# A graph layer and a mixture of experts in one kernel: the row scatters and gathers of a group issued eight in a row

## The chip, the core and the metric

The kernel runs on one core of a Trainium2 chip, in one launch. The metric is the device time of that launch in microseconds. The core has five engines with an instruction queue each: TensorE (PE in the profile, with PEld for its weight loads), VectorE (DVE), ScalarE (ACT), GpSimd (POOL) and SyncE (SP). They run independently of each other and meet only at semaphores. DMA transfers are issued from a queue of SP, ACT or POOL and tell a semaphore when they have landed.

## What is computed

The input is x, 128 blocks of 128 tokens with 128 features, and one 128 x 128 adjacency matrix for each block. Cut to what matters:

```python
x = x + gnn(layernorm(x), adj)      # per block: agg = eps*x + adj @ x ; h = agg @ W1 + b1 (512 wide)
                                    # h = silu(rmsnorm(h)) ; out = h @ W2 + b2
u = layernorm(x)
logits = u @ gate_w + gate_b        # 16 experts
top_v, top_i = top_k(logits, 2) ; w = softmax(top_v)
expert(e, u) = relu(u @ w1[e] + b1[e]) @ w2[e] + b2[e]     # 128 -> 256 -> 128
moe = sum over the 2 chosen experts of w * expert(top_i, u)
x = x + layernorm(u + moe) * gamma + beta
```

All of it is in float32. There are 16384 tokens, so 32768 pairs of a token and an expert.

## The kernel before, in words

The work has three stages, which overlap at their ends.

**Stage 1, the graph layer and the dispatch.** The 128 blocks are worked through in 32 groups of 4 blocks. A software pipeline of steps t holds several groups at once: step t loads group t+7, normalises group t+3, multiplies group t through W1, and writes out the routing of group t-3. For the routing, ACT writes the normalised rows of a group twice into the buffer `rows` (lines 758 to 773), one copy for each chosen expert; DVE works out the expert and the slot of each copy (lines 1034 to 1109, the last is `slot_i`, line 1102); ACT puts the tanh of the gate into the rows (line 800, semaphore `tanh_done`). Then POOL scatters the 8 times 128 rows of the group into the HBM tensor `dispatched`, where each expert has its own list (lines 484 to 497): 8 indirect DMAs for a group, one for each of the 4 blocks and each of the 2 choices. `rows` is a ring of three buffers (`RING`), and ACT waits at line 765 until the scatters of the group three before have landed, before it writes the same buffer again.

**Stage 2, the experts.** The lists are cut into tiles of 256 rows, 143 tiles at most (`NT`), by a table that DVE makes at the end of stage 1. The function `tile_step` of each engine handles a tile: SP loads its rows (`tin`) and its expert's weights (`wts`) some four tiles ahead and stores the result (`tout`) into the HBM tensor `results`; PE transposes (line 654), multiplies into the hidden layer (665) and out of it (680); ACT applies the relu (825); DVE copies the transposed tile (1221) and scales the result (1243, semaphore `t_out`). SP loads the first 12 tiles out of the lists of the first 22 groups; from the 16th tile on (`all_dispatched`) it has waited for all scatters.

**Stage 3, the way back.** POOL gathers the two results of each token of a group out of `results`: again 8 indirect DMAs of 128 rows for a group (lines 505 to 520), into a ring of nine buffers (`RINGM`), semaphores `moe_in`. DVE adds the two and takes their moments (`add_up`, line 1294, and `moments`), ACT normalises, DVE weighs, adds and hands over to SP, which stores `out`. From the 50th tile on (`MIX_FROM` is 49) every four tile steps hold one such turn (`post_step`), in program order on DVE and ACT; 23 turns (`MIXED`) lie among the tiles, the others behind the last one.

POOL's order in stage 3 is fixed: groups 0 to 31. Ahead of groups 0, 2, 4, 6, 9, 12, 15, 18, 21 and 24 it waits on `t_out` for the tiles that can hold rows of the coming groups (line 507); ahead of group 24 (`ALONE`) that is all of them. Ahead of every fourth group it waits for the places, from group 9 on for its ring buffer (line 511).

What the change touches are the waits of POOL for its own transfers. `BURST` is 4. Within a group, ahead of the fifth of the eight DMAs, POOL waits until the first four have landed: at line 493 for the scatters, and at line 517 for the gathers of the groups before the 25th. Ahead of each of the groups 1 to 23 of the gathers it waits besides until the whole group before has landed (line 513). Between two groups of scatters there is no such wait; they wait for `slot_done` and `tanh_done` of their group.

Of the kernel before, what the change touches and what calls it, by code (L numbers as in the profile page):

```python
# [6 lines left out]
GB = 4  # L7
# [5 lines left out]
TOPK = 2  # L13
# [7 lines left out]
RING = 3  # L21
# [13 lines left out]
ALONE = MIXED + 1  # L35
RINGM = 9
# [1 line left out]
PG = 4  # L38
PLACES_AT = (EARLY, 44, 52, 64, 76, 88, 100)
ROOM_M = 6  # L40
BURST = 4
NQ = NS * E
WROW = F + FC
LN_EPS = 1e-5
# [3 lines left out]
def gnn_moe(nc, x, adj_t, eps, w1, b1, rms_w, w2, b2, gate_w, gate_b, w_exp, w2_exp, b2_exp, gamma, beta, out):  # L48
# [9 lines left out]
    with ctx:  # L58
# [6 lines left out]
        def ring_of(name, n):  # L65
            return [sem(f"{name}{k}") for k in range(n)]
# [174 lines left out]
        scattered = ring_of("scattered", RING)  # L241
# [34 lines left out]
        moe_in = ring_of("moe_in", RINGM)  # L276
# [11 lines left out]
        def count(i, n, per=1, each=RING):  # L288
            return per * n if i is None else i * (per * each) + per * n

        def has(i, g, n=NG):
            return i is not None or 0 <= g < n

        def pipeline(eng, step, first, lead, turns, last, each=RING):
            for t in range(first, lead):
                step(None, t)
            if turns:
                with eng.Fori(0, turns) as i:
                    for k in range(each):
                        step(i, lead + k)  # L300
            for t in range(lead + turns * each, last):
                step(None, t)
# [7 lines left out]
        def moe_of(g):  # L310
            k = g % RINGM
            part, k = (room, k) if k < ROOM_M else (more_room, k - ROOM_M)
            n = GB * TOPK * D
            return part[:, k * n:(k + 1) * n].rearrange("p (j c d) -> p j c d", j=GB, c=TOPK)
# [21 lines left out]
        def _(sp):  # L336
# [36 lines left out]
            def places_of(entries, at, hi, lo=0):  # L373
                _, got = nc.values_load_multi_w_load_instructions(
                    entries[0:1, bass.ds(at, 1), lo:hi].rearrange("p t q -> p (t q)"),
                    engines=[mybir.EngineType.SP], min_val=0, max_val=E * CAP,
                    skip_runtime_bounds_check_because="the table holds rows of the tile list alone")
                return got
# [33 lines left out]
            for n in range(EARLY):  # L412
                if n >= RING2:
                    sp.wait_ge(t_out, n - RING2 + 1)
                tile_load(n, *places_of(first_table, n, 2))
            sp.wait_ge(pad_done, 1)
            _, starts = nc.values_load_multi_w_load_instructions(
                pad_row[0:1, 0:E // 2], engines=[mybir.EngineType.SP], min_val=0, max_val=E * CAP)
            for r in starts:
# [34 lines left out]
        @block.gpsimd  # L454
        def _(pool):
            nc.gpsimd.memset(ident[:], 0.0).then_inc(ini, 1)
            nc.gpsimd.memset(ln_eps[:], LN_EPS).then_inc(made, 1)
            nc.gpsimd.memset(ln_eps4[:], 4 * LN_EPS).then_inc(made, 1)
            nc.gpsimd.memset(ones_f[:], 1.0).then_inc(made, 1)
            pool.wait_ge(ini, 1)  # L460
            nc.gpsimd.affine_select(out=ident[:], in_=ident[:], compare_op=ALU.not_equal, fill=1.0, base=0,
                                    pattern=[[-1, P]], channel_multiplier=1).then_inc(made, 1)
            nc.gpsimd.memset(ones_b[:], 1.0).then_inc(made, 1)

            nc.gpsimd.memset(before[:], 0.0).then_inc(ini2, 1)
            nc.gpsimd.memset(rows[:], 0.0).then_inc(ini2, 1)
            nc.gpsimd.memset(pad[:], 0.0).then_inc(ini2, 1)
            nc.gpsimd.memset(carry[:, RING - 1], 0.0).then_inc(made2, 1)
            nc.gpsimd.iota(iota_e[:], pattern=[[1, E]], base=0, channel_multiplier=0).then_inc(made2, 1)
            nc.gpsimd.iota(base_i[:], pattern=[[CAP, E]], base=0, channel_multiplier=0).then_inc(made2, 1)  # L470
            nc.gpsimd.iota(above_i[:], pattern=[[CAP, E]], base=CAP, channel_multiplier=0).then_inc(made2, 1)
            nc.gpsimd.memset(tout[:], 0.0).then_inc(made2, 1)
            nc.gpsimd.iota(iota_ti[:], pattern=[[P, 2]], base=0, channel_multiplier=1).then_inc(made2, 1)
            pool.wait_ge(ini2, 3)
            nc.gpsimd.affine_select(out=before[:], in_=before[:], compare_op=ALU.is_gt, fill=-1.0, base=0,
                                    pattern=[[1, P]], channel_multiplier=-1).then_inc(made2, 1)
            for values, full, back in ((cap_t[:], CAP_T, (1 - E) * CAP_T), (jump[:, 1], 1, 1 - E)):
                nc.gpsimd.memset(values[:, :, 0:E - 1], float(full)).then_inc(made2, 1)
                nc.gpsimd.memset(values[:, 0:NS - 1, E - 1:E], float(back)).then_inc(made2, 1)
                nc.gpsimd.memset(values[:, NS - 1:NS, E - 1:E], float(full)).then_inc(made2, 1)  # L480
            nc.gpsimd.memset(hot[:], 0.0).then_inc(made2, 1)
            pool.wait_ge(made2, N_MADE2)

            def step(i, t):
                g = t - 3
                if has(i, g):
                    k = g % RING
                    pool.wait_ge(slot_done, count(i, g + 1))
                    pool.wait_ge(tanh_done, count(i, g + 1))
                    pool.nop(nofuse=True)  # L490
                    for n in range(GB * TOPK):
                        if n and n % BURST == 0:
                            pool.wait_ge(scattered[k], count(i, g // RING, 16 * GB * TOPK, 1) + 16 * n)
                            pool.nop(nofuse=True)
                        nc.gpsimd.indirect_dma_start(  # L495
                            dispatched, bass.IndirectOffsetOnAxis(slot_i[:, k, n:n + 1], 0),
                            rows[:, k, n // TOPK, n % TOPK, :], None).then_inc(scattered[k], 16)

            pipeline(pool, step, *P1)

            pool.wait_ge(x1_done, NG)
            pool.wait_ge(need_done, 2)
            _, needs = nc.values_load_multi_w_load_instructions(
                need[0:1, :], engines=[mybir.EngineType.Pool], min_val=FIRST, max_val=NT + LAG)
            for g in range(NG):
                if g == 0 or g in SEGS or g == ALONE:
                    pool.wait_ge(t_out, needs[len([c for c in SEGS if c <= g or g == ALONE])])
                if g % PG == 0:
                    pool.wait_ge(place_done, g // PG + 1)
                if g >= RINGM:  # L510
                    pool.wait_ge(p_n, g - RINGM + 1)
                if 1 <= g < ALONE:
                    pool.wait_ge(moe_in[(g - 1) % RINGM], 16 * GB * TOPK * ((g - 1) // RINGM + 1))
                pool.nop(nofuse=True)
                for n in range(GB * TOPK):
                    if g < ALONE and n and n % BURST == 0:
                        pool.wait_ge(moe_in[g % RINGM], 16 * (GB * TOPK * (g // RINGM) + n))
                    nc.gpsimd.indirect_dma_start(  # L518
                        moe_of(g)[:, n // TOPK, n % TOPK, :], None, results,
                        bass.IndirectOffsetOnAxis(place[:, g, n:n + 1], 0)).then_inc(moe_in[g % RINGM], 16)  # L520
# [201 lines left out]
        def _(act):  # L722
# [111 lines left out]
            for t in range(2, 7):  # L834
                tile_step(None, t)
            act.wait_ge(pad_done, 1)
            _, starts = nc.values_load_multi_w_load_instructions(
                pad_row[0:1, E // 2:E], engines=[mybir.EngineType.Activation], min_val=0, max_val=E * CAP)
            for t in range(7, 11):
# [535 lines left out]
```

## Time and profile before

| | |
|---|---|
| median of 3 runs | 972.52 us (968.66 to 974.22) |
| the profiled execution, its own time | 970.88 us |
| its span, first to last instruction | 969.0 us |
| PE busy | 774.2 us (80%) |
| DVE busy | 599.0 us (62%) |
| ACT busy | 551.6 us (57%) |
| POOL busy | 508.1 us (52%) |
| scatters, line 495 | 256 issues, mean 975 ns |
| gathers, line 518 | 184 + 72 issues, mean 985 and 980 ns |
| mean granted TensorE clock | 0.904 of full speed |

The page counts an engine as busy while one of its instructions runs; for an indirect DMA that is the time in which POOL makes the transfer ready, not the transfer itself. In a row of the timeline the bracket at the end is the idle time of the engine before the instruction and what ended it; "issue" means that nothing which the profile shows ended it. A row of the waits has the total time, the number of waits and the longest one.

### The profile page before, as it was taken

The numbers are of one execution on the slowest core, as the hardware profiler recorded it, in microseconds if no ns is written. First come the engines' busy times: TensorE is split into PE (matmuls) and PEld (weight loads), VectorE is DVE, ScalarE is ACT, GpSimd is POOL, SyncE is SP. The second block draws the span as 40 slices with busy tenths as digits, with TensorE's granted clock in tenths as the row PEclk, the third lists the DMA queues.
The fourth block names the chain that finished last, engine by engine and source line by source line (L and its number), as shares of the span: only waits on it lengthen the run. The fifth ranks groups of instructions, "written<-read, shape, count | busy, mean of one in ns | idle before, by whom it ended". The sixth has DMA issues, their size and how long they took to land. (4 is left out here: it accounts for less than half of the span.)

```text
span 969.0 us, 15762 instructions
## 1 busy us (share of the span) xinstructions
PE 774.2 (80%) x3649; PEld 509.3 (53%) x3650; DVE 599.0 (62%) x2164; ACT 551.6 (57%) x1123; POOL 508.1 (52%) x539
## 2 busy tenths in 40 slices
PE   4999999999999799858789999999977878872000
PEld 3455555555555455436567777777755656652000
DVE  2677887777777677746566666767645444443233
ACT  2799999999999978852123334454433333323121
POOL 2015666666666656666003555545555555547774
PEclk9999999999999999977799999999988888877555
DMA  5454444444444311143656777777866656653222
GB/s 153 149 179 143 149 153 143 148 148 149 149 146 148 136 37 46 46 111 104 175 138 171 187 181 194 208 212 203 219 168 166 169 152 172 170 138 116 73 81 79
DMA packets 136676, 140.76 MB, mean 145 GB/s; under 512 B 18323, under 2 KB 112291, under 8 KB 136358
## 3 DMA queue, kind: packets, MB, share of 16 engines
q1 hardware_dynamic: 117750, 102.67, 35.6%
q0 software_dynamic: 16384, 34.11, 12.7%
q10 hardware_dynamic: 2480, 3.34, 1.1%
q14 instruction: 46, 0.38, 0.1%
q8 instruction: 16, 0.26, 0.1%
HBM read 74.57 MB, written 65.49 MB: 145 GB/s over the span
## 5 line engine op out<-in xcount | busy, mean ns | idle before, releaser
L495 POOL DMA_INDIRECT dispatched<-rows,slot_i x256 | 249.5, 975 | 205.4 <-issue 130.3
L518 POOL DMA_INDIRECT work<-results,place x184 | 181.3, 985 | 194.8 <-issue 71.2
L825 ACT ACTIVATE hid<-bank,wts 128x256 f32<-128x256 f32 x286 | 120.0, 471 | 282.3 <-PE bank L665 282.2
L665 PE MATMUL bank<-tut,wts 128*128 128x256 f32 x572 | 165.5, 416 | 44.9 <-DVE tut L1221 39.6
L680 PE MATMUL bank<-w_all,hid 128*128 x1144 | 176.3, 300 | 0.0
L1243 DVE SCALAR_TENSOR_TENSOR tout<-bank,gate,tin 128x128 f32<-128x128 f32 x274 | 83.5, 347 | 128.7 <-PE bank L680 126.2
L680 PEld LDWEIGHTS bank<-w_all,hid 128*128 128x128 f32 x1144 | 148.2, 202 | 18.5 <-issue 2.9
L665 PEld LDWEIGHTS bank<-tut,wts 128*128 128x128 f32 x572 | 107.2, 209 | 59.5 <-DVE tut L1221 43.2
L544 PE MATMUL bank<-agg,w_sb 128*128 128x512 f32 x256 | 124.5, 609 | 0.0
L559 PE MATMUL bank<-work,w_sb 128*128 128x512 f32 x256 | 118.0, 604 | 3.8 <-ACT work L810 3.8
L518 POOL DMA_INDIRECT rows<-results,place x72 | 70.5, 980 | 50.6 <-issue 26.9
L1117 DVE SCALAR_TENSOR_TENSOR work<-bank,b_sb,rms_b 128x512 f32<-128x512 f32 x128 | 87.7, 743 | 7.9 <-PE bank L544 7.5
L810 ACT ACTIVATE work<-work,rms_sb 128x512 f32<-128x512 f32 x128 | 84.6, 711 | 0.4
L559 PEld LDWEIGHTS bank<-work,w_sb 128*128 128x128 f32 x256 | 47.9, 193 | 69.0 <-issue 50.7
L769 ACT ACTIVATE rows<-xs,nb,rs 128x256 f32<-128x256 f32 x128 | 66.3, 590 | 24.6 <-DMA dispatched<-rows,slot_i 17.6
L544 PEld LDWEIGHTS bank<-agg,w_sb 128*128 128x128 f32 x256 | 46.8, 193 | 46.9 <-issue 46.9
L654 PE MATMUL bank<-ident,tin 128*128 128x128 f32 x286 | 59.4, 292 | 14.4 <-DMA tin<-dispatched 12.9
L1221 DVE COPY tut<-bank 128x256 f32<-128x256 f32 x143 | 59.6, 417 | 14.4 <-PE bank L654 14.1
L1294 DVE TENSOR_TENSOR work<-work 128x512 f32<-128x512 f32 x23 | 15.9, 691 | 67.2 <-DMA work<-results,place 67.2
L786 ACT ACTIVATE xn<-xs,nb,rs 128x128 f32<-128x128 f32 x128 | 52.4, 484 | 4.7 <-DVE nb L1017 4.7
L1006 DVE BATCH_NORM_STATS2 bn<-xs 128x6 f32<-128x256 f32 x128 | 48.5, 421 | 9.9 <-DMA xs<-in_x 6.5
L654 PEld LDWEIGHTS bank<-ident,tin 128*128 128x128 f32 x286 | 35.9, 149 | 20.5 <-DMA tin<-dispatched 16.0
(190 smaller groups left out, 1029.7 us busy)
## 6 DMA issues: line engine op xcount, KB each, us to landing
tin<-dispatched SPq DMA_DIRECT2D x143, 132.0 KB, 2.8
wts<-in_w_exp SPq DMA_DIRECT2D x143, 129.0 KB, 2.8
results<-tout SPq DMA_DIRECT2D x26, 704.0 KB, 3.1
results<-tout SPq DMA_DIRECT2D x137, 128.0 KB, 2.0
xs<-in_x SPq DMA_DIRECT2D x32, 256.0 KB, 2.8
adj_sb<-in_adj_t SPq DMA_DIRECT2D x32, 256.0 KB, 3.2
out<-agg SPq DMA_DIRECT2D x32, 256.0 KB, 2.6
dispatched<-rows,slot_i POOLq DMA_INDIRECT x256, 2.4
```

Source lines behind the costliest of these rows:

```text
L495: nc.gpsimd.indirect_dma_start(dispatched, bass.IndirectOffsetOnAxis(slot_i[:, k, n:n + 1], 0), rows[:, k, n // TOPK, n % TOPK, :], None). ...
L518: nc.gpsimd.indirect_dma_start(moe_of(g)[:, n // TOPK, n % TOPK, :], None, results, bass.IndirectOffsetOnAxis(place[:, g, n:n + 1], 0)).th ...
L544: nc.tensor.matmul(h_ps[c][:, :], w1_sb[:, c * P:(c + 1) * P], agg[:, t % RING], start=True, stop=True).then_inc(h_done, 1)
L559: last = nc.tensor.matmul(out_ps[:, :], w2_sb[:, c, :], work[:, g % RING, c, :], start=(c == 0), stop=(c == HC - 1))
L654: last = nc.tensor.transpose(tut_ps[n % 2][:, a * P:(a + 1) * P], tin[:, k, a, 0:D], ident[:])
L665: last = nc.tensor.matmul(hid_ps[n % 2][:, c * TILE:(c + 1) * TILE], wts[:, k, c * P:(c + 1) * P], tut[:, n % 2, :], start=True, stop=True)
L680: last = nc.tensor.matmul(exp_ps[n % 2][:, a * D:(a + 1) * D], hid[:, n % 2, c, a * P:(a + 1) * P], w2_all[:, c, bass.ds(e, D)], start=Fal ...
L769: last = nc.scalar.activation(rows[:, k, j, :, 0:D], xs[:, bass.ds(count(i, g, GB) + j, 1), :].broadcast_to([P, TOPK, D]), ACT.Identity, b ...
L810: nc.scalar.activation(z, z, ACT.Silu, scale=rms_sb[:, c:c + 1]).then_inc(s_done, 1)
L825: last = nc.scalar.activation(hid[:, n % 2, c, :], hid_ps[n % 2][:, c * TILE:(c + 1) * TILE], ACT.Relu, bias=wts[:, k, F + c:F + c + 1], s ...
L1117: nc.vector.scalar_tensor_tensor(out=work[:, k, c, :], in0=h_ps[c][:, :], scalar=b1_sb[:, c:c + 1], in1=rms_b[:, k], op0=ALU.add, op1=ALU. ...
L1243: last = nc.vector.scalar_tensor_tensor(out=into[:, k, a, :], in0=exp_ps[n % 2][:, a * D:(a + 1) * D], scalar=gate[:, n % 2, a:a + 1], in1 ...
```

## The change

The middle waits go, in the scatters for all 32 groups and in the gathers for groups 0 to 23, and with each wait in the scatters one `nop` on POOL; the constant goes too. Line 513 stays, and so do the waits ahead of a group.

```diff
@@ -38,7 +38,6 @@
 PG = 4
 PLACES_AT = (EARLY, 44, 52, 64, 76, 88, 100)
 ROOM_M = 6
-BURST = 4
 NQ = NS * E
 WROW = F + FC
 LN_EPS = 1e-5
@@ -489,9 +488,6 @@
                     pool.wait_ge(tanh_done, count(i, g + 1))
                     pool.nop(nofuse=True)
                     for n in range(GB * TOPK):
-                        if n and n % BURST == 0:
-                            pool.wait_ge(scattered[k], count(i, g // RING, 16 * GB * TOPK, 1) + 16 * n)
-                            pool.nop(nofuse=True)
                         nc.gpsimd.indirect_dma_start(
                             dispatched, bass.IndirectOffsetOnAxis(slot_i[:, k, n:n + 1], 0),
                             rows[:, k, n // TOPK, n % TOPK, :], None).then_inc(scattered[k], 16)
@@ -513,8 +509,6 @@
                     pool.wait_ge(moe_in[(g - 1) % RINGM], 16 * GB * TOPK * ((g - 1) // RINGM + 1))
                 pool.nop(nofuse=True)
                 for n in range(GB * TOPK):
-                    if g < ALONE and n and n % BURST == 0:
-                        pool.wait_ge(moe_in[g % RINGM], 16 * (GB * TOPK * (g // RINGM) + n))
                     nc.gpsimd.indirect_dma_start(
                         moe_of(g)[:, n // TOPK, n % TOPK, :], None, results,
                         bass.IndirectOffsetOnAxis(place[:, g, n:n + 1], 0)).then_inc(moe_in[g % RINGM], 16)
```

## Rows read from the trace of the kernel before

**Rows 1.** The page: the span, and POOL's busy tenths in 40 slices.
```profile
span 969.0 us, 15762 instructions
POOL 2015666666666656666003555545555555547774
```

**Rows 2.** Waits by engine, whole span: total us, times, longest.
```profile
POOL dispatched L495 <- DMA dispatched<-rows,slot_i: 72.3, 32, 3.6
...
POOL work L518 <- DMA work<-results,place: 62.9, 25, 3.3
```

**Rows 3.** Timeline of POOL, stage 1: start us, us, instruction, idle before.
```profile
162.20 0.96 POOL L495 DMA_INDIRECT dispatched<-rows,slot_i  x1 [2.08 <-DMA dispatched<-rows,slot_i]
...
167.24 1.41 POOL L495 DMA_INDIRECT dispatched<-rows,slot_i  x1 [0.30 <-issue]
168.96 0.95 POOL L495 DMA_INDIRECT dispatched<-rows,slot_i  x1 [0.30 <-issue]
...
174.58 0.96 POOL L495 DMA_INDIRECT dispatched<-rows,slot_i  x1 [2.15 <-DMA dispatched<-rows,slot_i]
```

**Rows 4.** Timeline of DVE, stage 1: the slots of groups 0, 6 and 22.
```profile
62.32 0.17 DVE L1102 CAST slot_i<-slot_f 128x8 int32<-128x8 f32 x1
...
133.31 0.21 DVE L1102 CAST slot_i<-slot_f 128x8 int32<-128x8 f32 x1
...
327.60 0.17 DVE L1102 CAST slot_i<-slot_f 128x8 int32<-128x8 f32 x1
```

**Rows 5.** Waits of ACT from 119 to 330 us.
```profile
ACT rows L769 <- DMA dispatched<-rows,slot_i: 11.6, 18, 1.1
```

**Rows 6.** Timeline, end of stage 1: POOL, DVE, ACT and PE.
```profile
421.25 0.96 POOL L495 DMA_INDIRECT dispatched<-rows,slot_i  x1 [3.29 <-DMA dispatched<-rows,slot_i]
...
422.94 0.15 DVE L1017 SCALAR_TENSOR_TENSOR nb<-bn,rs 128x4 f32<-128x4 f32 x1
...
427.42 2.07 ACT L769 ACTIVATE rows<-xs,nb,rs 128x256 f32<-128x256 f32 x4 [6.07 <-DMA dispatched<-rows,slot_i]
...
429.54 1.12 PE L593 MATMUL bank<-ident,rows 128*128 128x128 f32 x4 [6.23 <-ACT rows L769]
```

**Rows 7.** Windows: PE, PEld, DVE, ACT, POOL busy, PEclk, DMA share, GB/s.
```profile
425.00:450.00 25.00, 15.89 (x62) 12.11 (x63) 7.24 (x40) 7.62 (x16) 16.27 (x17) 0.53 0.21 63
```

**Rows 8.** Timeline of POOL, stage 3: starts of groups 0, 10 (and its middle), 11.
```profile
516.55 0.98 POOL L518 DMA_INDIRECT work<-results,place  x1 [54.22 <-DVE tout L1243]
...
671.57 0.94 POOL L518 DMA_INDIRECT work<-results,place  x1 [3.25 <-issue]
...
679.23 0.94 POOL L518 DMA_INDIRECT work<-results,place  x1 [2.64 <-DMA work<-results,place]
...
687.34 0.94 POOL L518 DMA_INDIRECT work<-results,place  x1 [3.41 <-issue]
```

**Rows 9.** Timeline of POOL, stage 3: starts of groups 12 and 24, last gather.
```profile
703.33 0.94 POOL L518 DMA_INDIRECT work<-results,place  x1 [3.17 <-DMA work<-results,place]
...
876.91 0.94 POOL L518 DMA_INDIRECT rows<-results,place  x1 [0.30 <-issue]
...
958.54 0.94 POOL L518 DMA_INDIRECT work<-results,place  x1 [0.30 <-issue]
```

**Rows 10.** Line 518 alone: issue time ns, minimum, median, maximum.
```profile
L518 POOL DMA_INDIRECT work<-results,place x184: 938/944/1411, 516.5 to 958.5; - x184
```

**Rows 11.** Timeline of DVE: add_up of groups 0, 11 and 22; last tile.
```profile
587.18 0.68 DVE L1294 TENSOR_TENSOR work<-work 128x512 f32<-128x512 f32 x1
...
702.48 0.69 DVE L1294 TENSOR_TENSOR work<-work 128x512 f32<-128x512 f32 x1 [1.40 <-DMA work<-results,place]
...
864.44 0.69 DVE L1294 TENSOR_TENSOR work<-work 128x512 f32<-128x512 f32 x1 [3.96 <-DMA work<-results,place]
...
879.18 0.61 DVE L1243 SCALAR_TENSOR_TENSOR tout<-bank,gate,tin 128x128 f32<-128x128 f32 x2 [0.61 <-PE bank L680]
```

**Rows 12.** Windows of two stretches of stage 3, columns as in rows 7.
```profile
516.50:687.30 170.80, 162.55 (x986) 124.44 (x987) 111.13 (x354) 72.20 (x179) 87.54 (x88) 1.00 0.74 197
703.30:876.90 173.60, 135.57 (x710) 103.11 (x711) 82.38 (x267) 59.52 (x153) 92.51 (x96) 0.85 0.60 161
```

**Rows 13.** Waits of PE from 520 to 590 us.
```profile
PE bank L654 <- DMA tin<-dispatched: 2.9, 9, 0.5
```

## The prediction, made before the changed kernel was run

> **What bounds the kernel now.** The page's shares mislead: POOL is busy for little more than half of the span [rows 1], yet from 516.55 us to the end it sets the time. I read first POOL's waits [rows 2]: all 32 groups of scatters wait once for landed transfers, 72.3 us in all, and the gathers wait for theirs as well. Then I read its timeline at three places.
>
> In stage 1 a group of scatters takes eight issues, each 0.96 us and 0.30 us apart, one of them stretched to 1.41, and one wait of some 2.1 us in the middle; the next group then follows after the usual 0.30 us, so POOL has no slack [rows 3]. The slots of DVE show what that does: the first six steps take (133.31 - 62.32) / 6 = 11.83 us each, the next sixteen (327.60 - 133.31) / 16 = 12.14 us [rows 4]. What passes the delay on is ACT, which waits for its `rows` buffer in 18 steps [rows 5].
>
> In stage 3 POOL starts group 0 at 516.55 us, released by a tile, and group 24 at 876.91 us after only 0.30 us of idleness [rows 8, 9]. So the wait for all tiles ahead of group 24 does not hold it; its own pace does. From 516.55 to 687.34 us that pace is 170.79 / 11 = 15.53 us a group, from 703.33 to 876.91 us it is 173.58 / 12 = 14.47 us [rows 8, 9]. Meanwhile DVE's turns come every (702.48 - 1.40 - 587.18) / 11 = 10.35 us until they meet the gathers, and every (864.44 - 702.48) / 11 = 14.72 us after that, when `add_up` waits for landings [rows 11]. The tiles stand behind `add_up` in DVE's queue, so they slow with it: the granted clock falls to a mean of 0.85 and PE is busy for 135.57 of 173.6 us, against 1.00 and 162.55 of 170.8 us before [rows 12].
>
> **The change, part by part.** Each sum starts from the profiled execution, 970.88 us with a span of 969.0 us; it is 1.6 us under the median of the runs shown.
>
> *Scatters, steady part.* A group becomes eight issues at 0.96 + 0.30 us, 10.1 us, with the stretched one 10.5 us [rows 3]. That is under the step's own 11.83 us [rows 4], so POOL waits for each group's tanh again, as it does at the start, and ACT for no scatter. The gain is 16 steps times 0.31 us = 5.0 us. Bounds: nothing, and the whole of ACT's waiting, 11.6 us [rows 5]; I take the pace of the undelayed steps, since it comes from the same program in the same run.
>
> *Scatters, end of stage 1.* ACT writes the last group's rows at 427.42 us after waiting 6.07 us for the scatters of group 28, and PE waits 6.23 us behind it [rows 6]. This group's middle wait was 3.29 us [rows 6], that of the group before it the usual 2.1, and POOL ran from the one into the other. Without both the landing comes some (3.29 - 0.30) + (2.10 - 0.30) = 4.8 us earlier. Next late is DVE's `nb` at 422.94 + 0.15 = 423.09 us [rows 6], so the gain is 427.42 - 423.09 = 4.3 us. PE's granted clock has a mean of 0.53 over the next 25 us, so it lies almost throughout at the lower of its levels, 1.2 of 2.4 GHz, after PE has idled [rows 6, 7]. At full clock its 15.89 us of work would take up to 7.9 us less, but there remains an idle stretch before it, so I count nothing for the clock and keep 7.9 us for the range. The lower bound is 3.0 us, the group's own wait alone. The sixteenth tile waits for all scatters too, but the table and SP's stores stand before it; I take nothing.
>
> Stage 3 then starts 5.0 + 4.3 = 9.3 us earlier, at 507.2 us, as its release by a tile moves with stage 1.
>
> *Gathers, groups 0 to 23.* In the first eleven groups the middle waits lie between 2.20 and 3.15 us and add up to 28.5 us (one is the 2.64 us of group 10 [rows 8]). What is left in their place is the 0.30 us between two issues, so a group loses 28.5 / 11 - 0.30 = 2.29 us and takes 15.53 - 2.29 = 13.24 us. I use this pace for all 24 groups, because the tiles will keep the traffic of the first stretch, 197 GB/s instead of 161 [rows 12]. Is the eighth gather's landing later than the fourth's was? The trace has no eight in a row with tiles beside them. The nearest row is the end of stage 3, where 64 gathers go out without a wait and the last, issued at 958.54 us [rows 9], has landed when `add_up` runs 2.6 us later: no backlog, without the tiles' traffic. So I take zero; at worst everything saved comes back there, 2.29 us a group.
>
> The issue itself could suffer. The rows have a median of 944 ns and a maximum of 1411 ns over 184 gathers [rows 10], among the same DVE work as will lie beside them, so I keep the means that stand in the paces. With every issue at the maximum instead of some 0.98 us, a group would take 13.24 + 8 x 0.43 = 16.7 us, more than now. The Trainium skill, "SBUF — State Buffer", section "SBUF: two separate sides", has a rule for such stretches: GpSimd cannot write a transfer's descriptors while a VectorE instruction holds their shared port in certain fast modes. The rows show a stretch in a few issues only, which fits the rule but not a sum made by it.
>
> 24 groups take 317.8 us instead of 360.4, so POOL reaches group 24 at 507.2 + 317.8 = 825.0 us.
>
> *The tiles.* They must not be later than that. Undelayed, the turn of group 22 stands at 587.18 - 9.3 + 22 x 10.35 = 805.6 us. Its gathers land at 507.2 + 23 x 13.24 - 0.85 = 810.9 us (group 11 landed 0.85 us before group 12 started [rows 9, 11]), so only the last turns wait at all. The last tile ends 15.3 us after that turn [rows 11], at 826.2 us. Group 24 started 2.9 us before the last tile ended [rows 9, 11], which gives 823.3 us for the wait that stays: POOL decides, by 2 us.
>
> *The end.* From group 24 on nothing changes: 969.0 - 876.91 = 92.1 us. The span is 825.0 + 92.1 = 917.1 us and the time 919.0 us; as a sum, 970.88 - 5.0 - 4.3 - 42.6.
>
> **The rivals.**
> *The wait moves to the group wait.* With tiles beside them the eight queue up, and line 513 ends later by part of what was saved. For it: the group waits are already 3.2 and 3.4 us where the end's landing takes 2.6. Against it: issues 1.25 us apart did not queue at the end [rows 9]. If gathers are served only every 1.5 us, four more cost 1.0 us a group: 919 + 24 = 943 us. If everything comes back, 970.88 - 9.3 = 962 us.
>
> *More than the sum.* If landings stay as cheap as in the slow stretch, whose twelve middle waits lie between 1.79 and 3.00 us with a mean of 2.07, a group takes 14.47 - 1.77 = 12.7 us, and the undelayed tiles decide: 805.6 + 15.3 - 2.9 = 818 us at group 24, 912 us in all. With the clock's 7.9 us it is 904 us.
>
> *Slower: tile loads come late.* Gathers in a longer row take DMA time from `tin`, PE waits at line 654, and DVE's `t_out` holds POOL at group 24. Some 121 tiles end between 516.55 and 879.8 us [rows 8, 11], 3.0 us each; undelayed ones take 10.35 / 4 = 2.59 us. It decides from 3.08 us on (9.3 us more over 121 tiles), so from 0.49 us of waiting per tile. The rows show 2.9 us over some 27 tiles, 0.11 each [rows 13]. With 0.6 us per tile: 507.2 + 121 x 3.19 - 2.9 + 92.1 + 1.9 = 984 us. The Trainium skill, "DMA: Bandwidth & Descriptors", section "Queues, rings and completion order", says that each DMA engine takes turns between its queues packet by packet; a longer row would then delay a tile load by a packet at each turn and no further. The row fits that, but does not show it.
>
> *Slower: stretched issues.* If DVE's denser work stretched every gather to 1.41 us [rows 10], 24 groups would cost 24 x 3.4 us more than forecast, 1002 us. Against it stands the median.
>
> *It does nothing.* Rows 2 show that the waits taken out are real, so only an unseen limit behind them would give 971 us.
>
> **How the numbers follow.** About 0.5%, 5 us, is what a measurement of this kernel can tell from no change. Forecast (919) 0.62; partly given back (943) 0.13; wholly (962) 0.04; more than the sum (904 to 912) 0.15; no change 0.02; slower by late tile loads 0.03, by stretched issues 0.01. Faster takes the first four: 0.94; same 0.02; slower 0.04. From 903 to 943 us the range holds the forecast, the better case and the half given back, 0.90 before the errors of their terms.
>
> **What would show it.** Right: no scatter and no `add_up` among the tiles waits for a landing; steps of 11.83 us throughout stage 1; groups of gathers every 13.2 us; the clock at 1.00 through the tiles; group 24 near 825 us, with 92 us behind it. Wrong: group waits well over 3.4 us (the wait moved), more than 0.11 us of `tin` waiting per tile, or a group 24 that waits for `t_out` by more than a few us (the tiles decide).

## The result, and the profile after

The changed kernel takes 916.18 us (median of 9 runs, 912.86 to 918.15) against 970.97 us for the kernel before (10 runs): a ratio of 0.9436, 95% interval 0.9416 to 0.9456. The forecast was 919 us, the range 903 to 943. The profiled execution has a span of 914.2 us. The changed file is one line shorter up to the scatters, four lines from there to the gathers and six after them, so line 495 is now 491, 518 is 512, 769 is 763, 1102 is 1096, 1243 is 1237 and 1294 is 1288.

The page of the changed kernel: the span, POOL's busy tenths and the granted TensorE clock in 40 slices.

```profile
span 914.2 us, 15730 instructions
...
POOL 2006666666666664667500556555655665567774
PEclk9999999999999989997888999999999999986555
```

POOL is busy for nearly as long as before, 503.7 us against 508.1, in less time; its count of profiled instructions is unchanged. The clock's nines now reach to the last tiles.

Timeline of POOL in the changed kernel, stage 1: one group of scatters and the start of the next (start us, duration us, in brackets the idle time before).

```profile
165.05 0.96 POOL L491 DMA_INDIRECT dispatched<-rows,slot_i  x1 [2.05 <-issue]
...
170.10 0.96 POOL L491 DMA_INDIRECT dispatched<-rows,slot_i  x1 [0.30 <-issue]
...
173.89 0.96 POOL L491 DMA_INDIRECT dispatched<-rows,slot_i  x1 [0.30 <-issue]
176.93 0.95 POOL L491 DMA_INDIRECT dispatched<-rows,slot_i  x1 [2.08 <-issue]
```

Eight issues take 9.8 us, and the idle time has moved to the head of the group, where POOL waits for the next group instead of its own landings; a row of [rows 3] has it in the middle. The rows name no releaser, but ACT's tanh for the group (line 794) ends some 0.8 us before each of the two starts, at 164.29 and at 176.16 us.

Timeline of DVE, the slots of groups 0, 6 and 22, as in [rows 4].

```profile
64.46 0.17 DVE L1096 CAST slot_i<-slot_f 128x8 int32<-128x8 f32 x1
...
135.63 0.17 DVE L1096 CAST slot_i<-slot_f 128x8 int32<-128x8 f32 x1
...
325.44 0.17 DVE L1096 CAST slot_i<-slot_f 128x8 int32<-128x8 f32 x1
```

A step takes 11.86 us throughout: (135.63 - 64.46) / 6 and (325.44 - 135.63) / 16. Between 85 and 330 us ACT no longer waits for a scatter at all; before, it did in 18 steps [rows 5].

Timelines of ACT and PE at the end of stage 1, then two windows (PE, PEld, DVE, ACT, POOL busy, PEclk, DMA share, GB/s), which answer to [rows 6, 7].

```profile
421.52 2.07 ACT L763 ACTIVATE rows<-xs,nb,rs 128x256 f32<-128x256 f32 x4 [2.41 <-DMA dispatched<-rows,slot_i]
...
423.64 1.12 PE L587 MATMUL bank<-ident,rows 128*128 128x128 f32 x4 [2.56 <-ACT rows L763]
```

```profile
422.50:440.00 17.50, 11.85 (x44) 8.92 (x45) 4.96 (x32) 5.80 (x13) 13.23 (x15) 0.51 0.22 70
440.00:447.50 7.50, 7.50 (x51) 5.98 (x51) 6.14 (x26) 2.52 (x6) 5.67 (x7) 1.00 0.51 129
```

PE still idles and its granted clock still falls to the lower level (1.2 of 2.4 GHz), but it is back at full after some 17 us.

Timeline of POOL in stage 3: starts of groups 0, 11 and 12, the middle of group 11, the start of group 24 and the last gather, as in [rows 8, 9].

```profile
507.69 0.98 POOL L512 DMA_INDIRECT work<-results,place  x1 [58.53 <-DVE tout L1237]
...
653.14 0.94 POOL L512 DMA_INDIRECT work<-results,place  x1 [3.77 <-issue]
...
658.47 0.94 POOL L512 DMA_INDIRECT work<-results,place  x1 [0.30 <-issue]
...
666.30 0.94 POOL L512 DMA_INDIRECT work<-results,place  x1 [3.14 <-DMA work<-results,place]
...
822.74 0.94 POOL L512 DMA_INDIRECT rows<-results,place  x1 [0.30 <-issue]
...
903.80 0.94 POOL L512 DMA_INDIRECT work<-results,place  x1 [0.30 <-issue]
```

The first eleven groups come every (653.14 - 507.69) / 11 = 13.22 us, all 24 in 315.05 us or 13.13 us each. Behind group 24 come 914.2 - 822.74 = 91.5 us, before 92.1.

Timeline of DVE, `add_up` of groups 0, 11 and 22 and the last tile, and then the windows of stage 3 up to group 24, which answer to [rows 11, 12].

```profile
578.76 0.68 DVE L1288 TENSOR_TENSOR work<-work 128x512 f32<-128x512 f32 x1
...
692.16 0.68 DVE L1288 TENSOR_TENSOR work<-work 128x512 f32<-128x512 f32 x1
...
811.83 0.69 DVE L1288 TENSOR_TENSOR work<-work 128x512 f32<-128x512 f32 x1 [4.26 <-DMA work<-results,place]
...
826.26 0.61 DVE L1237 SCALAR_TENSOR_TENSOR tout<-bank,gate,tin 128x128 f32<-128x128 f32 x2 [0.62 <-PE bank L674]
```

```profile
507.70:653.10 145.40, 138.50 (x838) 106.06 (x839) 94.60 (x300) 59.32 (x146) 86.83 (x88) 1.00 0.76 202
653.10:822.70 169.60, 157.20 (x942) 120.59 (x941) 108.22 (x353) 79.37 (x204) 101.58 (x104) 0.98 0.78 211
```

Only the turns of groups 21 and 22 wait for a landing among the tiles, 2.72 and 4.26 us, where the turns from group 11 on did before. The second stretch now runs like the first, with PE busy for 93% of it at a clock of 0.98, where it was 78% at 0.85.

### The profile page after: what moved, and what is told of

Read it like the earlier page. It is cut to its first block and busy times, and to the rows that moved or that the text cites. A ratio compares the mean times of both kernels' runs of the same rounds, so it can differ in the third digit from the quotient of the medians.

```text
span 914.2 us, 15730 instructions
## 1 busy us (share of the span) xinstructions
PE 758.3 (83%) x3649; PEld 500.3 (55%) x3650; DVE 597.0 (65%) x2164; ACT 551.3 (60%) x1123; POOL 503.7 (55%) x539
## 5 line engine op out<-in xcount | busy, mean ns | idle before, releaser
L491 POOL DMA_INDIRECT dispatched<-rows,slot_i x256 | 245.6, 959 | 196.2 <-issue 185.9
L512 POOL DMA_INDIRECT work<-results,place x184 | 179.1, 974 | 165.3 <-issue 76.2
L674 PE MATMUL bank<-w_all,hid 128*128 x1144 | 169.8, 293 | 0.0
L659 PE MATMUL bank<-tut,wts 128*128 128x256 f32 x572 | 154.3, 394 | 12.7 <-DVE tut L1215 7.2
L674 PEld LDWEIGHTS bank<-w_all,hid 128*128 128x128 f32 x1144 | 142.1, 195 | 17.7 <-issue 1.1
L659 PEld LDWEIGHTS bank<-tut,wts 128*128 128x128 f32 x572 | 101.4, 198 | 23.5 <-DVE tut L1215 8.4
L1215 DVE COPY tut<-bank 128x256 f32<-128x256 f32 x143 | 59.5, 417 | 10.7 <-PE bank L648 10.3
L848 ACT ACTIVATE adj_sb<-work,nb,rs 128x128 f32<-128x128 f32 x92 | 39.4, 486 | 11.2 <-issue 6.2
```

The costliest lines, as they stand in the source:

```text
L491: nc.gpsimd.indirect_dma_start(dispatched, bass.IndirectOffsetOnAxis(slot_i[:, k, n:n + 1], 0), rows[:, k, n // TOPK, n % TOPK, :], None). ...
L512: nc.gpsimd.indirect_dma_start(moe_of(g)[:, n // TOPK, n % TOPK, :], None, results, bass.IndirectOffsetOnAxis(place[:, g, n:n + 1], 0)).th ...
L659: last = nc.tensor.matmul(hid_ps[n % 2][:, c * TILE:(c + 1) * TILE], wts[:, k, c * P:(c + 1) * P], tut[:, n % 2, :], start=True, stop=True)
L674: last = nc.tensor.matmul(exp_ps[n % 2][:, a * D:(a + 1) * D], hid[:, n % 2, c, a * P:(a + 1) * P], w2_all[:, c, bass.ds(e, D)], start=Fal ...
```

## The experiments

Theory: POOL's wait for a transfer that it has just issued costs the latency that is left of that transfer, and it sets the time wherever POOL has no slack: in stage 1 against the step of the other engines, in stage 3 always. The rivals were that the wait would move to the next one (the gathers are served more slowly than they are issued), that the tile loads suffer, and that the tiles decide before POOL does. Each ratio is against the kernel before, run on the same chip.

**Each half of the change alone.** The scatters' wait taken out of the kernel before:

```diff
-                        if n and n % BURST == 0:
-                            pool.wait_ge(scattered[k], count(i, g // RING, 16 * GB * TOPK, 1) + 16 * n)
-                            pool.nop(nofuse=True)
```

> The scatters' middle waits go, the gathers keep theirs. Theory (POOL's own pace sets the time in stage 3, and stage 1 only moves its start): stage 3 starts some 9 to 11 us earlier and then runs as in the kernel before, groups 15.5 and later 14.5 us apart; 962 us against 971. Rival (an earlier stage 1 is swallowed by a later wait, the table or the tiles): 971 us. Rival (the gain of the whole change came mostly from stage 1 and the clock): 940 us or less.

Measured: 954.23 us, ratio 0.9894 (0.9848 to 0.994). The kernel before took 966.67 us beside it, so it is the ratio that counts: 10 us of 971, with 6 to 15 in the interval, or 961 us where 962 was expected. And the gathers' wait taken out of the kernel before:

```diff
-                    if g < ALONE and n and n % BURST == 0:
-                        pool.wait_ge(moe_in[g % RINGM], 16 * (GB * TOPK * (g // RINGM) + n))
```

> The gathers' middle waits go, the scatters keep theirs. Theory: stage 1 as before, stage 3 starts at about 516.5 us and its groups come every 13.2 us, so group 24 starts 45 us earlier than before, at about 832 us; 925 us against 971 before and 916 with both. The two parts add up: 971 - 9 - 45. Rival (the parts do not add, since the tiles decide once the gathers are fast): 916 us, as with both.

Measured: 924.63 us, ratio 0.9568 (0.953 to 0.9605), so 42 us of 971. POOL's timelines, each with the start of group 0 and, for the first kernel, that of group 24:

```profile
504.59 0.98 POOL L515 DMA_INDIRECT work<-results,place  x1 [58.56 <-DVE tout L1240]
...
859.95 0.95 POOL L515 DMA_INDIRECT rows<-results,place  x1 [0.30 <-issue]
```

```profile
515.85 0.98 POOL L516 DMA_INDIRECT work<-results,place  x1 [50.69 <-DVE tout L1241]
```

The scatters move the start of stage 3 by 11 to 12 us and leave its groups at 355.36 / 24 = 14.8 us; the gathers leave the start at 515.85 us, and group 24 follows at 830.41 us, 13.1 us a group. The parts add up within their intervals: 10.3 + 41.9 = 52 us, against 1 - 0.9436 of 971, or 55 us, for both. The rivals of a swallowed stage 1 and of parts that do not add are out.

**The wait that stays, taken away and moved.** Line 513 of the kernel before, which the change kept:

```diff
-                if 1 <= g < ALONE:
-                    pool.wait_ge(moe_in[(g - 1) % RINGM], 16 * GB * TOPK * ((g - 1) // RINGM + 1))
```

> The changed kernel without the wait for the landed group ahead of groups 1 to 23 of the gathers. Theory (the landing latency, not a queue, is what a wait costs): a group takes 10.4 us where nothing else holds POOL, add_up never waits among the tiles, and the wait for all tiles ahead of group 24 decides: it ends some 8 us earlier than now, at about 815 us; 908 us against 916. Rival (the gathers are served more slowly than they are issued): groups still come every 13 us or so, 916 us. Rival (more gathers in flight make the tile loads late): more than 0.5 us of waiting for tin per tile, 920 us or more.

Measured: 906.1 us, ratio 0.9379 (0.9345 to 0.9412), just below the changed kernel's interval. POOL's timeline, the starts of groups 21 and 24, and PE's waits from 506 to 818 us:

```profile
736.92 0.94 POOL L510 DMA_INDIRECT work<-results,place  x1 [9.18 <-DVE tout L1235]
...
812.65 0.94 POOL L510 DMA_INDIRECT rows<-results,place  x1 [44.29 <-DVE tout L1235]
```

```profile
PE bank L646 <- DMA tin<-dispatched: 8.3, 19, 1.1
```

POOL is through with group 23 some 44 us before the tiles, which now decide by the wait for all tiles. Where no tile holds POOL, groups follow each other at about 10.4 us. That alone does not rule out a queue of landings, since POOL waits for none here; but `add_up` waits for no landing among the tiles, and the next run looks at the landings themselves. The tile loads are hardly late, 8.3 us over 312 us of tiles, against 2.9 over 70 us before [rows 13]. Then the same wait, moved into the middle of the next group:

```diff
-                if 1 <= g < ALONE:
-                    pool.wait_ge(moe_in[(g - 1) % RINGM], 16 * GB * TOPK * ((g - 1) // RINGM + 1))
...
                 for n in range(GB * TOPK):
+                    if n == 4 and 1 <= g < ALONE:
+                        pool.wait_ge(moe_in[(g - 1) % RINGM], 16 * GB * TOPK * ((g - 1) // RINGM + 1))
```

> As many waits as the changed kernel has, but each one four issues later: the wait for the landed group g-1 stands ahead of the fifth gather of group g. Theory (a wait costs what is left of the latest landing when it is reached, and nothing by itself): after four more issues, 5 us, the group has landed, so no wait is seen in the middle of a group; 908 us, as with no group wait at all. Rival (what costs is the wait instruction and its refill, wherever it stands): 916 us.

Measured: 905.48 us, ratio 0.9378 (0.9344 to 0.9412), the same as without it. POOL's timeline, the fourth and the fifth gather of group 3, with the wait between them:

```profile
539.63 0.94 POOL L512 DMA_INDIRECT work<-results,place  x1 [0.30 <-issue]
540.88 0.94 POOL L512 DMA_INDIRECT work<-results,place  x1 [0.30 <-issue]
```

The idle time ahead of the fifth gather is 0.30 or 0.31 us in every group. As many waits, and they cost nothing where the group had four more issues' time to land. So nothing queues up behind the eight gathers, and it is the latency of the newest transfer that a wait costs, not the wait.

**The wait for all tiles.** With the group wait gone too, group 24 waits for no more than its segment's tiles:

```diff
-                if g == 0 or g in SEGS or g == ALONE:
-                    pool.wait_ge(t_out, needs[len([c for c in SEGS if c <= g or g == ALONE])])
+                if g == 0 or g in SEGS:
+                    pool.wait_ge(t_out, needs[len([c for c in SEGS if c <= g])])
...
-                if 1 <= g < ALONE:
-                    pool.wait_ge(moe_in[(g - 1) % RINGM], 16 * GB * TOPK * ((g - 1) // RINGM + 1))
```

> As without the group wait, and group 24 waits for no more tiles than its segment needs; only groups 25 and 29 wait for the tiles of theirs, the latter for all. Theory (with the landing waits gone, the wait for all tiles ahead of group 24 is what holds POOL, 44 us of idleness there): groups 24 to 28 go out among the tiles, only 29 to 31 after the last one, so the last gather is issued five groups of 10.3 us earlier, at about 843 us; 906 - 51 = 855 us, or up to 865 us if the turns of DVE and ACT left for after the tiles need more than 4 us each. Rival (the end is bound by DVE's and ACT's turns, not by the gathers): more than 885 us.

Measured: 865.98 us, ratio 0.8949 (0.8919 to 0.8978), the fastest of all, and 1 us beyond the slow end of what was expected. POOL's timeline, the starts of groups 25 and 29 and the last gather:

```profile
781.48 0.94 POOL L510 DMA_INDIRECT rows<-results,place  x1 [3.36 <-DVE tout L1235]
...
822.61 1.06 POOL L510 DMA_INDIRECT work<-results,place  x1 [0.30 <-issue]
...
854.60 0.95 POOL L510 DMA_INDIRECT work<-results,place  x1 [0.30 <-issue]
```

The last gather goes out 12 us later than the 843 us expected, since POOL reaches group 29 only at 822.61 us by its own pace, after the tiles' end at 818.0 us (on the way the tiles had held it ahead of groups 21 and 25), and issues more slowly than 10.3 us a group behind it. The last turns are held by the gathers again. The same edit alone, with the group wait kept, is the control:

```diff
-                if g == 0 or g in SEGS or g == ALONE:
-                    pool.wait_ge(t_out, needs[len([c for c in SEGS if c <= g or g == ALONE])])
+                if g == 0 or g in SEGS:
+                    pool.wait_ge(t_out, needs[len([c for c in SEGS if c <= g])])
```

> The changed kernel with its wait for the landed group kept, but group 24 waits for no more tiles than its segment needs. Theory (in the changed kernel POOL reaches group 24 just as the tiles end, held by its own pace): no change, 914 to 917 us; group 29 waits for no tile either. Rival (the wait for all tiles holds POOL in the changed kernel as it does without the group wait): 10 us less or more than that, 906 us or under.

Measured: 914.92 us, ratio 0.9458 (0.9412 to 0.9504): no change, as expected. POOL's timeline, the start of group 24:

```profile
820.62 0.94 POOL L512 DMA_INDIRECT rows<-results,place  x1 [0.30 <-issue]
```

In the changed kernel the wait for all tiles holds nothing.

**The price of a wait, in stage 3 and in stage 1.** Two more middle waits than the kernel before had in each group of gathers, none in the scatters:

```diff
                 for n in range(GB * TOPK):
+                    if g < ALONE and n and n % 2 == 0:
+                        pool.wait_ge(moe_in[g % RINGM], 16 * (GB * TOPK * (g // RINGM) + n))
```

> The changed kernel with a wait for the landed gathers ahead of the third, fifth and seventh of each group before the 25th, three middle waits where there was one. Theory (each wait costs the landing left over, 1.8 us in slowed stretches to 2.3 us in fast ones, and the sum stands on POOL's path): a group takes 13.2 + 3 x 1.8 to 2.3 = 18.6 to 20.1 us, and group 24 starts at 950 to 990 us; 1045 to 1085 us. Rival (part of a landing is queueing, which shrinks with fewer gathers in flight): under 1020 us.

Measured: 1043.55 us, ratio 1.0779 (1.0749 to 1.0809), 1.5 us beyond the fast end of what was expected and far from the rival's 1020 us. POOL's timeline, group 7 and the start of group 8:

```profile
640.99 0.94 POOL L514 DMA_INDIRECT rows<-results,place  x1 [3.67 <-DMA rows<-results,place]
...
645.79 0.94 POOL L514 DMA_INDIRECT rows<-results,place  x1 [2.61 <-DMA rows<-results,place]
...
650.71 0.94 POOL L514 DMA_INDIRECT rows<-results,place  x1 [2.45 <-DMA rows<-results,place]
...
655.03 0.94 POOL L514 DMA_INDIRECT rows<-results,place  x1 [2.14 <-DMA rows<-results,place]
...
659.57 0.94 POOL L514 DMA_INDIRECT rows<-results,place  x1 [2.34 <-issue]
```

Each middle wait takes 2.1 to 2.6 us here, and 2.34 us in the mean of all 72, which is 2.04 us beside the 0.30 that remains without one. Group 24 starts at 950.04 us instead of 822.74: 127 us, or 1.77 us for each wait. The rest came back at the group waits, which fell from a mean of 3.2 us to 2.5. So the rival may hold in a small part, but two things changed at once, and no run separates them: fewer gathers stand in a row ahead of each wait, and the traffic is lighter, 148 GB/s between 506 and 950 us. And two middle waits in the scatters of the changed kernel:

```diff
                     for n in range(GB * TOPK):
+                        if n in (3, 6):
+                            pool.wait_ge(scattered[k], count(i, g // RING, 16 * GB * TOPK, 1) + 16 * n)
+                            pool.nop(nofuse=True)
```

> The changed kernel with two middle waits in each group of scatters, ahead of the fourth and the seventh, where the kernel before had one. Theory (POOL against a step of 11.86 us: nothing is lost until its group takes longer than that): a group takes some 13.9 us, POOL paces stage 1 from the first steps on, a stall of the other engines halfway is swallowed, and the last rows are written 50 to 60 us later; 965 to 980 us. Rival (each wait costs the same): twice what one cost, about 940 us.

Measured: 989.32 us, ratio 1.0219 (1.0184 to 1.0254). Timeline of POOL, starts of groups 1 and 31 of the scatters and group 0 of the gathers:

```profile
84.65 1.31 POOL L494 DMA_INDIRECT dispatched<-rows,slot_i  x1 [0.30 <-issue]
...
520.56 0.96 POOL L494 DMA_INDIRECT dispatched<-rows,slot_i  x1 [0.30 <-issue]
...
580.82 0.98 POOL L515 DMA_INDIRECT work<-results,place  x1 [45.42 <-DVE tout L1240]
```

Stage 1 follows POOL at (520.56 - 84.65) / 30 = 14.5 us a group, and stage 3 starts 73 us later than in the changed kernel. The price is that of a threshold, not of a wait: the first wait cost 10 to 13 us in all (the scatters alone, and the kernel with only the gathers' waits taken out, ratio 0.9568, against the changed one), the second over 60. The time came 9 us beyond the slow end of what was expected: the 64 waits take 2.45 us in the mean and not 2.1, so a group takes 14.5 us and not 13.9, which makes some 19 us over 30 groups.

## Why the prediction was right

**POOL's own pace sets stage 3.** Right. Forecast 13.24 us a group and group 24 at 825.0 us; measured 13.13 and 822.74. That POOL and not the tiles decides there, by 2 us in the forecast, is shown by the control: without the wait for all tiles nothing changes. That the margin is small is shown as well, since without the group wait the tiles took over after 10 us of gain. My 2 us rested on a wrong reading, though: in the kernel before, the wait for all tiles did not hold group 24, so its 2.9 us ahead of the last tile's end were no time of release. In the kernel without the group wait it does hold it, and group 24 starts 5.05 us ahead of that end (812.65 against 817.70 us). By this the tiles would have released group 24 of the changed kernel at 821.8 us, only 0.9 us before POOL came.

**No price for eight in a row.** Right, and it was the open term. The group waits ahead of groups 1 to 11 are 2.7 to 3.8 us, 3.19 us in the mean; before, the mean was 3.14 us (two of them in [rows 8]). With the wait in the middle of the next group, the eight have landed within four more issues in every group, beside the tiles.

**Issues not stretched.** Right. The median of an issue is 944 ns as before [rows 10]:

```profile
L512 POOL DMA_INDIRECT work<-results,place x184: 938/944/1368, 507.7 to 903.8; - x184
```

**Scatters, steady part, 5.0 us.** From the slots of group 0 to those of group 22 it was 265.28 us [rows 4] and is 260.98: 4.3 us instead of 5.0, as a step takes 11.86 and not 11.83 us.

**Scatters, end of stage 1, 4.3 us.** Right in its place, slightly oversized. From the slots of group 22 to ACT's last rows it was 99.82 us [rows 4, 6] and is 96.08, so 3.7 us. The scatter lands still later than DVE's `nb`, which I had named as next: ACT's wait of 2.41 us ends with the landing, not with `nb`. Behind that, up to the start of stage 3, another 3.0 us went (89.13 us before, 86.17 now). I had counted nothing there and kept the clock's 7.9 us for the range; the stretch at the lower level now ends at 440 us, where before its mean was 0.53 over the 25 us up to 450 [rows 7]. But these 3.0 us are not shown to come from the change, by the clock or otherwise: the kernel with only the gathers' waits taken out still has the scatters' waits, and it takes 85.18 us there, less than the changed kernel. Their cause stays open.

Stage 3 starts 8.9 us earlier on the profile's time, where 9.3 was forecast. Measured from the slots of group 0, which come 2.1 us later in this execution, it is 11.0 us; against the kernel with only the gathers' waits taken out it is 8.5 us by the same measure (451.69 and 443.23 us).

**The tail, 92.1 us.** Right, 91.5. So the forecast of the span was 2.9 us too long: stage 3 starts 0.5 us later than forecast, its 24 groups take 2.7 us less, the tail 0.6 us less. That the start is so close is in part luck: the two terms of stage 1 fell 1.3 us short and this execution began 2.1 us later, and the 3.0 us of open cause made up for most of both.

**The rivals.** The wait did not move to the group wait. The tile loads are not late; PE's waits for them from 508 to 827 us:

```profile
PE bank L648 <- DMA tin<-dispatched: 8.2, 20, 1.0
```

That is more than the 4.4 us of the kernel before over the same 121 tiles, but 0.07 us a tile, below the 0.11 named as a sign. More than the sum did not come, since the landings stayed those of the busy stretch, and the tiles ended at 826.9 us as forecast (826.2). That rival was priced with a mean of 2.07 us for the slow stretch; the twelve waits have a mean of 2.15 us, which changes little. Two signs of being right were missed by a little: two turns of `add_up` among the tiles still wait for a landing, and the clock's mean in the second stretch is 0.98 and not 1.00.

## What to carry to other kernels

An engine that issues transfers should not wait for the newest of them: a wait on a group that is half a group old cost nothing here, where the same wait on the newest gathers took 1.8 to 3.2 us each time, against 0.30 us without one. Whether such a wait costs anything depends on the slack of the issuing engine, so compare its period with the period of the step that it serves, and expect a threshold. Read the bound from the timeline of the engine whose groups follow each other without waiting for any other engine, even where its busy share is 52%.

## What was not expected

Four gathers' time was enough for a whole group to land, at a DMA share of 0.77 and 212 GB/s in all; so a wait that leaves the newest four transfers out hid the whole latency here. And a version with two waits less than the changed kernel takes 865.98 us, some 5% below it: the wait for all tiles, which holds nothing in the changed kernel, became worth 40 us as soon as the group wait was gone.
